# An attention and quantized feed-forward kernel: the first GELU, one activation load and a PSUM ring moved

**Profiler page.** How to read it: one execution, slowest core, us unless ns; L and a number is a source line. 1 busy time by engine, 2 the same in 40 slices (tenths; PEclk the granted TensorE clock), 3 DMA queues, 4 the chain that set the end, 5 groups by cost and what they waited for, 6 DMA issues and landing times.

```text
span 2755.5 us, 22071 instructions; the slowest of 8 cores (2742.6 to 2755.5 us)
## 1 busy us (share of the span) xinstructions
PE 1689.4 (61%) x6912; PEld 696.3 (25%) x6912; DVE 994.3 (36%) x993; ACT 1089.7 (40%) x1558; POOL 129.6 (5%) x112
## 2 busy tenths in 40 slices
PE   0999862396989111116766676686568656665854
PEld 0444320143433000002322222232123222222321
DVE  2113423401343744441542604236223535053261
ACT  0421116242121312324445554544654465546445
POOL 0000002300000511010000000000000000000000
PEclk9999986698999555557878768898578887787985
DMA  6300133501012287673100050100320100511001
GB/s 201 93 22 16 61 127 110 190 16 54 16 46 77 72 257 258 237 251 121 48 31 31 0 184 31 61 31 1 132 81 31 45 17 16 168 54 39 31 0 61
DMA packets 72543, 228.63 MB, mean 83 GB/s; under 512 B 6768, under 2 KB 7024, under 8 KB 66032
## 3 DMA queue, kind: packets, MB, share of 16 engines
q1 hardware_dynamic: 61680, 181.09, 20.1%
q0 software_dynamic: 10752, 46.14, 4.4%
HBM read 181.07 MB, written 46.14 MB: 82 GB/s over the span
## 4 chain that ended last, share of the span: by engine, by line
PE 49%; ACT 16%; DVE 12%; DMA 11%; issue 7%; PEld 2%; DVEq 1%; PEldq 1%; SPq 0%; ACTq 0%; POOL 0%; POOLq 0%
PE ps L857 23%; PE ps L298 8%; PE ps L420 5%; DMA weffs<-PL 4%; PE ps L361 4%; PE ps L1090 3%; ACT PL L1033 3%; PE ps L837 2%; PEld ps L496 2%; DMA PL<-xt 2%; DVE PL L1025 2%; DVE PL L1023 2%; DVE PL L627 2%; DVE PL L624 2%; PE ps L839 2%
## 5 line engine op out<-in xcount | busy, mean ns | idle before, releaser
L857 PE MATMUL ps<-PL 128*128 128x512 bf16 x3072 | 741.1, 398 | 263.1 <-ACT PL L1033 237.7
L857 PEld LDWEIGHTS ps<-PL 128*128 128x128 bf16 x3072 | 310.7, 102 | 672.2 <-issue 347.0
L298 PE MATMUL ps<-PL 128*128 128x512 bf16 x1024 | 228.7, 386 | 145.1 <-DVE PL L214 63.5
L1001 DVE TENSOR_TENSOR e2s<-e2s,m2s 128x512 f32<-128x512 f32 x32 | 22.1, 691 | 560.0 <-ACT e2s L993 560.0
L725 PE MATMUL ps<-PL 32*128 32x512 bf16 x48 | 28.4, 592 | 277.3 <-DVEq L748 253.8
L880 ACT ACTIVATE PL<-ps,fb 128x512 bf16<-128x512 f32 x192 | 132.2, 689 | 165.7 <-PE ps L839 165.4
L893 DVE SCALAR_TENSOR_TENSOR PL<-ps,fb,PL 128x512 f32<-128x512 f32 x192 | 144.2, 751 | 92.0 <-PE ps L857 92.0
L298 PEld LDWEIGHTS ps<-PL 128*128 128x128 bf16 x1024 | 101.2, 99 | 272.1 <-issue 156.8
L496 PE MATMUL ps<-PL 128*128 128x512 bf16 x640 | 141.5, 385 | 20.6 <-ACTq L173 20.6
L1090 PE MATMUL ps<-eye,PL 128*128 128x128 f32 x256 | 107.7, 445 | 71.8 <-ACT m2s L1104 48.2
L837 PE MATMUL ps<-PL,ones_b 128*128 128x512 bf16 x192 | 76.6, 399 | 117.5 <-ACT sqd L883 117.3
(11 more groups left out here) (84 smaller groups left out, 1712.9 us busy)
## 6 DMA issues: line engine op xcount, KB each, us to landing
PL<-weffs SPq DMA_DIRECT2D x24, 2048.0 KB, 9.2
PL<-xt SPq DMA_DIRECT2D x32, 1024.0 KB, 6.0
PL<-qw_t SPq DMA_DIRECT2D x48, 512.0 KB, 5.1
PL<-sc_t SPq DMA_DIRECT2D x48, 512.0 KB, 6.6
x1s<-PL POOLq DMA_DIRECT2D x16, 1024.0 KB, 11.6
PL<-x1s SPq DMA_DIRECT2D x64, 256.0 KB, 6.6
out<-PL POOLq DMA_DIRECT2D x32, 512.0 KB, 3.6
weffs<-PL POOLq DMA_DIRECT2D x48, 256.0 KB, 6.2
```

The lines of the kernel that those rows point to most:

```text
L298: last = e.matmul(ps[bank][:], bfv(area + c * 512, 1024)[:, s * 128:(s + 1) * 128], xtbf[:, c * 2048 + tc * 512:c * 2048 + (tc + 1) * 512] ...
L857: last = e.matmul(ps[bank][:], bfv(WSL[sl], 8192)[:, c * 1024 + s * 128:c * 1024 + (s + 1) * 128], src_mv[:, c * 512:(c + 1) * 512], start ...
```

**Starting point.**

- measured times, two runs: 2757.02 and 2934.3 us, median 2845.66 us
- profiled execution: time: 2757.16 us
- profiled execution: span of the slowest core: 2755.5 us (cores 2742.6 to 2755.5 us)
- TensorE matmul busy: 1689.4 us, 61% of the span
- ScalarE busy: 1089.7 us, 40%
- VectorE busy: 994.3 us, 36%
- GpSimd busy: 129.6 us, 5%
- mean granted TensorE clock, slowest core: 0.795
- DMA traffic: 228.63 MB, mean 83 GB/s

**Task.**

```python
x = L0_attn_X                                     # (16, 2048, 1024) f32
...
scores = einsum('bie,bje->bij', q, k) / sqrt(E)    # causal, softmax over axis -2
x = _layernorm(x + einsum('bij,bje->bie', attn, v))
...
# feed-forward on x, three blocks; every weight is dequantized, with a LoRA term
w = (q / 7.5 - 1.0) * repeat(scale, 16, axis=1)    # 1024 x 1024, six of them
base = einsum('btd,od->bto', x, w) + bias
lora = einsum('btr,or->bto', einsum('btd,rd->btr', x, la), lb)
...
for blk in range(3):
    y = _qlora_linear(h, w[2*blk])
    y = gelu(_layernorm(y, gamma[blk], beta[blk]))
    h = _qlora_linear(y, w[2*blk + 1]) + h
x = _layernorm(x + h)
```

**Change tried.** The change has three parts. The LoRA products of dequantization rotate over two pairs of PSUM banks (4 and 5, 6 and 7) where they rotated over three. The load of the first token tile of the feed-forward part, and its cast to bfloat16, are emitted before dequantization. In every block, the GELU of a pair's first tile is emitted right behind the second tile's first product, ahead of the end of the second tile's layer norm.

```diff
             def _(e):
                 for c in range(EC):
-                    bank = (4, 6, 0)[c % 3]
-                    if c >= 3:
-                        wt(e, "ve", dq_ve[c - 3])
+                    bank = 4 + 2 * (c % 2)
+                    if c >= 2:
+                        wt(e, "ve", dq_ve[c - 2])
...
-        def emit_group(gname, ts, ex_x1=None, ex_cast=None, hook=None):
+        def emit_group(gname, ts, ex_x1=None, ex_cast=None, hook=None,
+                       pre=None):
...
-            xm[ts[0]] = x1_load(ts[0], (ex_x1 or {}).get(ts[0], ()))
+            if ts[0] not in xm:
+                xm[ts[0]] = x1_load(ts[0], (ex_x1 or {}).get(ts[0], ()))
...
                 for t in ts:
                     y_mms(t, w1, wl[w1], cm[t], "y1", fbcols[w1])
+                    if t != ts[0]:
+                        gel[ts[0]] = apply_gelu(ts[0], blki, fin[ts[0]])
                     fin[t] = ln_fin2(t)
                 for t in ts:
-                    gel[t] = apply_gelu(t, blki, fin[t])
+                    if t not in gel:
+                        gel[t] = apply_gelu(t, blki, fin[t])
...
+        xm0 = x1_load(0, (("ve", attn_end["ve"]),))
+        cm0 = cast_in(0, IBASE[0], xm0)
+
         scope("dequant")
         for w in range(6):
             dequant_w(w)
...
-        ygrp["guard"][0] = ("ve", dq_end["ve"])
-        ygrp["guard"][1] = ("ve", dq_end["ve"])
-        ex0 = {0: (("ve", attn_end["ve"]),),
-               1: (("se", dq_end["se"]), ("ve", dq_end["ve"]),
+        ex0 = {1: (("se", dq_end["se"]), ("ve", dq_end["ve"]),
...
-        emit_group("ffng0", (0, 1), ex_x1=ex0, ex_cast=exc0)
+        emit_group("ffng0", (0, 1), ex_x1=ex0, ex_cast=exc0,
+                   pre={0: (xm0, cm0)})
```

More of the change, by code:

```diff
@@ L1126, in build_program @@
         fbcols = [fb[:, w * 8:(w + 1) * 8] for w in range(6)]
-        def emit_group(gname, ts, ex_x1=None, ex_cast=None, hook=None):
+        def emit_group(gname, ts, ex_x1=None, ex_cast=None, hook=None,
+                       pre=None):
             nonlocal_osb = None
             scope(gname)
-            xm = {}
+            xm = dict((t, m[0]) for t, m in (pre or {}).items())
             wl = {}
-            cm = {}
+            cm = dict((t, m[1]) for t, m in (pre or {}).items())
             for j in (0, 1):
@@ L1140, in emit_group @@
             for t in ts[1:]:
-                xm[t] = x1_load(t, (ex_x1 or {}).get(t, ()))
+                if t not in xm:
+                    xm[t] = x1_load(t, (ex_x1 or {}).get(t, ()))
             for t in ts:
-                cm[t] = cast_in(t, IBASE[t % 2], xm[t],
-                                extra=(ex_cast or {}).get(t, ()))
+                if t not in cm:
+                    cm[t] = cast_in(t, IBASE[t % 2], xm[t],
+                                    extra=(ex_cast or {}).get(t, ()))
             for blki in range(3):
```

**After the run.** Faster: a run takes 1.2% less time than it did.

| | before | after |
|---|---|---|
| measured time, median | 2760.3 us (15 runs) | 2724.4 us (16 runs) |
| ratio of after to before | | 0.988, 95% interval 0.9855 to 0.9905 |
| profiled execution: span of the slowest core | 2755.5 us | 2725.2 us |
| spans of the eight cores | 2742.6 to 2755.5 us | 2700.5 to 2725.2 us |
| end of attention's statistics to first feed-forward matmul, mean of 8 cores | 345.3 us | 357.0 us |

The last two lines of the table are worked out, core by core, from the start of the last attention statistics matmul (L577), the start of the first feed-forward matmul (L857) and the core's span. So the change costs 11.7 us ahead of the feed-forward part and gains 49.1 us in it.

What follows compares the result with a forecast made beforehand. TensorE was taken to be held, idle 19.80 us, where two token tiles pass from first to second product in each feed-forward block. 2757 - 50 (feed-forward) + 16 (early load) = 2723 us, range 2695 to 2762.

Steps and rivals of the forecast that it cites:

- TensorE starts 13 us sooner in each of 12 blocks: Between first and second feed-forward products, TensorE restarts at 1682.5 instead of 1695.60, as the first tile's GELU starts earlier.
- Most of the 13 us is given back, because the second tile's two passes stand ahead of the evictions on VectorE: In the second feed-forward product, TensorE fills four banks by about 1691 and stalls until about 1698 behind VectorE's passes.
- 4.2 us a block remain, 50 us in all: In each feed-forward block the second tile's second product starts at about 1707 instead of 1711.2, with 2 us allowed for half clock.
- The early load delays dequantization by 22 us and gives 6 us back: At dequantization's start, loads queue behind the tile's on SyncE, four chunks (22 us) late; dropping the end load returns about 6.
- The two-bank ring costs nothing: In dequantization, two bank pairs cost no time, because banks turn over far faster than chunks arrive.
- The strongest way to slower: Feed-forward stall swallows the whole gain and dequantization starts 30 us late, about 2785 us; chance of slower 0.07.

**Why the prediction was right.**

The sentences in bold below, behind the first, are the steps of the prediction.

**The main cause.** The kernel got 1.2% faster because the first tile's GELU no longer waits for the end of the second tile's layer norm. With that move alone, and the rest of the kernel as before, it took 2714.27 us, 0.9807 of before (0.9789 to 0.9825), against 0.988 for the whole change. The prediction said 2723 us, and the median was 2724.4 us. That it is so close is in part luck: the cost of the early load was put 4 us too high and the gain of the feed-forward part 1 us too high, so that the terms as measured would have given about 2720 us.

**TensorE starts 13 us sooner in each of 12 blocks.** Right: its waits for GELU fell from 237.7 to 80.1 us in all, which is 13.1 us a block. The first tile's two VectorE passes of 4.42 us now run under the second tile's matmuls, and GELU is no longer queued on ScalarE behind the second tile's layer-norm end.

**Most of the 13 us is given back, because the second tile's two passes stand ahead of the evictions on VectorE.** Right, and shown from both sides. The changed kernel has 12 new waits of TensorE for the first eviction of the second product, 73.4 us in all, with its four PSUM banks full. Leaving one of the second tile's two passes out of the changed kernel cut the wait from 6.53 to 1.21 us in the block read, and the time to 2639.28 us, 0.9547 of before; the same pass left out of the kernel before changed nothing (0.999, 0.9976 to 1.0003). VectorE could have begun to evict the first bank long before: TensorE restarted at 1683.98 and the eviction came at 1698.58, as it is behind the passes in program order. The Trainium skill, "Perfetto Trace Analysis", section "Tensor Engine Instruction (MATMUL, LD_WEIGHTS)", says that VectorE, ScalarE and GpSimd take their work strictly in order; this trace agrees, with an eviction that starts at 1698.58, where the pass ends (1698.66).

**4.2 us a block remain, 50 us in all.** Right: the feed-forward part became 49.1 us shorter on the mean of the eight cores, and 52.2 us with the move alone. The prediction allowed 2 us a block for TensorE's lower clock behind the wait for the first eviction (0.51 for 5.5 us in the block read), and that was a little too small: there the same 144 matmuls took 2.7 us more than before. Where that wait was cut to 1.21 us and the clock stayed up, the matmuls behind it took 2.67 us less.

**The early load delays dequantization by 22 us and gives 6 us back.** The mechanism was right and both terms were somewhat off. The load waits for the stores of the attention output, for 79.6 us; SyncE issued it at 989.12, and the first loads of dequantization behind it at 994.92, where they had been issued at 920.78. The first chunk came when it was forecast to (1004.5 us on the clock of the kernel before, against 1003). On the mean of the eight cores the last chunk was 20.2 us late instead of 22, and 8.5 us came back instead of 6, as the first feed-forward matmul followed the last chunk by 4.7 us where before it did by 13.2. The 6 us stood for the transfer alone; the first weight's load also left SyncE's queue some 5 us earlier, no longer behind the tile's eight parts. So the cost is 11.7 us where 16 were forecast, and with the early load alone the kernel took 2779.74 us, 1.005 of before (1.0031 to 1.0069).

**The two-bank ring costs nothing.** Borne out by the stage: with the early load and three bank pairs the part ahead of the feed-forward took 358.9 us, with two pairs 357.0 us. The ring was not run by itself, so a small effect of its own is not excluded.

**The strongest way to slower** was that the stall swallows the whole gain while dequantization starts 30 us late, giving 2785 us. Dequantization did start 34.9 us late, but at its last chunk 20.2 us of that were left. The stall took 73.4 of the 157.6 us gained at the GELU, and most of the rest that was lost went to the second spell at the lower clock, 2.7 us in the block read; 49.1 us were left.

**What to carry to other kernels.**

When work is moved ahead on one engine's queue, ask what then stands in front of whom: here the wait at the GELU shrank by 13 us, but the second tile's passes came to stand in front of the evictions, and about 4 us a block were left. To price such a pass, leave it out in both orders; it was worth nothing in one and 7 us in the other. A load that waits for a store holds everything behind it on its queue, so an early place in the program is not an early start: here the last chunk of dequantization came 20.2 us later, the transfer taken out of its end gave 8.5 us back, and the net cost was 11.7 us.

**What the runs showed of the hardware.**

The length of a wait had a second price that was larger than expected. Behind TensorE's wait of 6.53 us, the granted clock was 0.51 for 5.5 us (1.2 GHz); behind one of 1.21 us, in the kernel with one pass less, it stayed at 1.00 (2.4 GHz). Behind a wait of 5.38 us, earlier in a block of the kernel before, it was 0.50. Cutting the wait therefore saved 7.0 us a block where the pass itself takes 4.42 us, and 84 us in all where 54 were expected.
